# Mixture keys: groups of 24 components over a ring of 40 buffers, and another split of one subtraction between GpSimd and VectorE

## The edit

Groups have 24 components (8 a block, 24 in all) instead of 12. The two sets of 12 buffers become a ring of 20 pairs; four of its pairs lie in the tiles vals and h, whose contents are stored to HBM ahead of the stage and loaded again at its end. Of the 12 pairs of a group VectorE subtracts the maximum (kept as a minimum of negatives) in 5, spread over the group, and GpSimd in 7; GpSimd squares two pairs in 12 between its subtractions. The loops are unrolled. The exponential of the change of the minimum is written over its input, the zeros for the row buffers come from the tile scaled, and the copy of the last minimum falls away. In the diff the removed lines of the engines' programs are left out; they are the lines of the function above.

```diff
+                if spilled is not None:
+                    h_words, h_home, vals_home = spill
+                    sp.dma_start(h_home, h_words).then_inc(spilled, 16)
+                    sp.wait_ge(ones_set, 2)
+                    for first in range(0, NT, 4):
+                        for r in range(4):
+
+                            n = len(items) - NT + first + r
+                            sp.wait_ge(ring.free[n % 4], n // 4 + 1)
+                        sp.dma_start(vals_home[:, first * VW:(first + 4) * VW],
+                                     vals[:, first:first + 4, :].rearrange("p t e -> p (t e)")).then_inc(spilled, 16)
...
+                sp.wait_ge(spilled, 16 * 5)
...
-def mixture_keys(nc, k, sem, tab, keys, k_pieces, row_buffers):
-    G = 12
-    D = 6
-    SQUARES = (4, 6)
-    SQ = SQUARES[1] - SQUARES[0]
-    PART = 2
-    EXPS = D // PART + G - D
-    POOLS = (G - D) // PART
-    PARTS = G // PART
-    LATE = PARTS - 2
+def mixture_keys(nc, k, sem, tab, keys, k_pieces, row_buffers, h, vals, h_home, vals_home):
+    G = 24
     NG = C // G
     BLOCKS = 3
     W = N // 2
+    GROUPS = BLOCKS * NG
+    HALF = G // 2
+    PAIRS_ALL = GROUPS * HALF
+    OWN = 16
+    RING = OWN + 4
+    LENT = 8
+    LAG = 2
+    LEAD = 1
+    DVE_PAIRS = (0, 3, 5, 7, 10)
+    POOL_PAIRS = (6, 11)
+    POOL_AFTER = {2: 6, 8: 11}
+    SCALE_AT = HALF - 2
+    assert LENT == PAIRS_ALL % RING
-        buf = sb("buf", [P, 2, G, W])
+        buf = sb("buf", [P, OWN, 2, W])
         neg_max = sb("neg_max", [P, 2, W])
-        last_neg_max = sb("last_neg_max", [P, W])
-        zeros = sb("zeros", [P, ZERO_TILES, C])
-        drop, alpha, scaled, mixed = (sb(x, [P, W]) for x in ("drop", "alpha", "scaled", "mixed"))
+        drop, scaled = (sb(x, [P, W]) for x in ("drop", "scaled"))
+        h_words = h[:].rearrange("p t c -> p (t c)")
+        val_words = vals[:].rearrange("p t e -> p (t e)")
+        mixed = h_words[:, 2 * W:3 * W]
+        def pair(q):
+            s = q % RING
+            if s < LENT:
+                return buf[:, s]
+            if s >= LENT + 4:
+                return buf[:, s - 4]
+            if s == LENT + 3:
+                return h_words[:, 0:2 * W].rearrange("p (u w) -> p u w", u=2)
+            return val_words[:, (s - LENT) * 2 * W:(s - LENT + 1) * 2 * W].rearrange("p (u w) -> p u w", u=2)
...
+                def squares(q):
+                    if q >= PAIRS_ALL or by_pool(q):
                         return
+                    if q >= RING:
+                        act.wait_ge(summed, q - RING + 1)
+                    for u in range(2):
+                        nc.scalar.activation(pair(q)[:, u, :], keys[:, q // (C // 2), :], ACT.Square, scale=column(0, q, u),
+                                             bias=column(1, q, u)).then_inc(squared, 1)
+                def exps(q):
+                    if by_dve(q):
+                        act.wait_ge(off_dve, 2 * (dve_pairs_before(q) + 1))
+                        nc.scalar.activation(pair(q), pair(q), ACT.Exp, scale=-1.0).then_inc(exped, 1)
                         return
+                    act.wait_ge(off_pool, q - dve_pairs_before(q) + 1)
+                    for u in range(2):
+                        nc.scalar.activation(pair(q)[:, u, :], pair(q)[:, u, :], ACT.Exp, scale=-1.0,
+                                             bias=column(2, q, u)).then_inc(exped, 1)
+                def logarithm(ch):
+                    act.wait_ge(total_ready, (ch + 1) * NG + 1)
+                    if ch:
+                        act.wait_ge(pieces_ready, ch)
+                    nc.scalar.activation(mixed, total[((ch + 1) * NG - 1) % 2][:], ACT.Ln).then_inc(log_ready, 1)
+                for q in range(LEAD):
+                    squares(q)
+                for n in range(GROUPS + 1):
+                    for p in range(HALF):
+                        squares(n * HALF + p + LEAD)
+                        if (n - 1) * HALF + p >= LAG:
+                            exps((n - 1) * HALF + p - LAG)
+                        if n and p == 3:
                             act.wait_ge(dropped, n)
+                            nc.scalar.activation(drop[:], drop[:], ACT.Exp).then_inc(alpha_ready, 1)
+                        if n % NG == 1 and n > NG and p == 5:
+                            logarithm(n // NG - 1)
+                for q in range(PAIRS_ALL - LAG, PAIRS_ALL):
+                    exps(q)
+                logarithm(BLOCKS - 1)
             @block.vector
             def _(dve):
+                def minimum(n, j):
+                    q = n * HALF + j // 2
+                    wait_squared(dve, q, j % 2)
+                    if n or j:
+                        dve.wait_ge(lowered, n * G + j)
+                    if n >= 2 and j == G - 1:
+                        dve.wait_ge(dropped, n)
+                        dve.wait_ge(off_pool, (n - 1) * (HALF - len(DVE_PAIRS)))
+                        if n % NG == 1 and n > NG:
+                            dve.wait_ge(kept_ready, n // NG)
+                    if n and j == 0:
+                        dve.wait_ge(snapped, n)
+                    out = lowest[:] if j < G - 1 else neg_max[:, n % 2, :]
+                    if n % NG == 0 and j == 0:
+                        nc.vector.tensor_scalar(out, pair(q)[:, j % 2, :], column(2, q, j % 2), None, ALU.subtract).then_inc(lowered, 1)
                     else:
+                        nc.vector.scalar_tensor_tensor(out=out, in0=pair(q)[:, j % 2, :], scalar=column(2, q, j % 2),
                                                        in1=lowest[:] if j else snap[:],
                                                        op0=ALU.subtract, op1=ALU.min).then_inc(lowered, 1)
+                def take_off(q):
+                    for u in range(2):
+                        nc.vector.scalar_tensor_tensor(out=pair(q)[:, u, :], in0=pair(q)[:, u, :], scalar=column(2, q, u),
+                                                       in1=snap[:], op0=ALU.subtract, op1=ALU.subtract).then_inc(off_dve, 1)
+                nc.vector.memset(total[1][:], 0.0).then_inc(total_ready, 1)
+                for n in range(GROUPS + 1):
+                    if n:
                         dve.wait_ge(snapped, n)
+                    for p in range(HALF):
+                        if n and by_dve(p):
+                            take_off((n - 1) * HALF + p)
+                        if n < GROUPS:
+                            minimum(n, 2 * p)
+                            minimum(n, 2 * p + 1)
+                        if n and p == SCALE_AT:
                             dve.wait_ge(alpha_ready, n)
                             dve.wait_ge(total_ready, n)
+                            if n == 1:
+                                dve.wait_ge(filled, 16 * sum(rows.shape[0] for rows in row_buffers) // (ZERO_TILES * P))
+                            nc.vector.tensor_tensor(scaled[:], total[n % 2][:], drop[:], ALU.mult).then_inc(scaled_ready, 1)
+                    if n < GROUPS:
+                        dve.wait_ge(lowered, (n + 1) * G)
+                        if n:
+                            dve.wait_ge(off_dve, 2 * n * len(DVE_PAIRS))
+                        nc.vector.tensor_copy(snap[:], neg_max[:, n % 2, :]).then_inc(snapped, 1)
                 finish(dve, nc.vector, BLOCKS - 1)
             @block.gpsimd
             def _(pool):
+                def squares(n, p):
+                    q = n * HALF + p
+                    if q >= RING:
+                        pool.wait_ge(summed, q - RING + 1)
+                    before = pool_squares_before(q)
+                    for u in range(2):
+                        nc.gpsimd.tensor_scalar(pair(q)[:, u, :], keys[:, q // (C // 2), :], column(0, q, u), column(1, q, u),
+                                                ALU.mult, ALU.add).then_inc(pool_chain, 1)
+                    for u in range(2):
+                        pool.wait_ge(pool_chain, before + u + 1)
+                        nc.gpsimd.tensor_tensor(pair(q)[:, u, :], pair(q)[:, u, :], pair(q)[:, u, :], ALU.mult).then_inc(squared_pool, 1)
+                nc.gpsimd.memset(scaled[:], 0.0).then_inc(zeroed, 1)
+                for n in range(GROUPS + 1):
+                    if n:
+                        pool.wait_ge(lowered, n * G)
+                        if n > 1:
+                            pool.wait_ge(scaled_ready, n - 1)
+                        if (n - 1) % NG == 0:
+                            nc.gpsimd.memset(drop[:], -HUGE).then_inc(dropped, 1)
+                        else:
+                            nc.gpsimd.tensor_tensor(drop[:], neg_max[:, (n - 1) % 2, :], neg_max[:, n % 2, :], ALU.subtract).then_inc(dropped, 1)
+                    for p in range(HALF):
+                        q = (n - 1) * HALF + p
+                        if n and not by_dve(q):
+                            nc.gpsimd.tensor_tensor(pair(q), pair(q),
```

(178 more changed lines are left out.)

12 lines of the change are left out of this document (4 added, 8 removed).

## The program it belongs to

```python
x = tok_embed[idxs] ... # embedding, two linear layers, gelu
qkv = (x @ Wqkv + bqkv).reshape(b, n, H, D, 3)              # b=4, n=512, H=12, D=16
keys = jnp.transpose(k, (0, 2, 1, 3)).reshape(b, n, e)      # e=192
log_mix = jax.nn.log_softmax(mix_coef)
std = jnp.exp(0.5 * logvar)
z = (keys[:, :, :, None] - mean[None, None, :, :]) / std    # 192 means for each of 192 components
comp_lp = -0.5 * (z * z) - jnp.log(std) - 0.5 * LOG_2PI
key_mix = jax.nn.logsumexp(comp_lp + log_mix, axis=-1)
energy = jnp.einsum('bhqd,bhkd->bhqk', q, key_mix)
att = jax.nn.softmax(energy, axis=-1) / jnp.sqrt(e)
# then: an attention and a mixture of experts, a differential attention, and a second mixture of experts
```

## The kernel as it stood

| | |
|---|---|
| median of 3 runs | 3225.38 us (3224.79 to 3240.04) |
| profiled execution | 3236.03 us, span 3234.0 us |
| busy over the span | PE 82%, DVE 70%, ACT 57%, POOL 47% |
| page, slices 2 to 17 of 40 (81 us each) | DVE mostly 9 tenths, PE and ACT 8 to 9, POOL 8 |
| TensorE's granted clock in the windows of 100 us read from 200 to 1,400 us | 1.00 of full speed |

### Its profile

One profiled execution on the slowest core, in us unless ns is written; L12 is line 12 of the kernel. 1 busy time (PEld: TensorE's weight loads), 2 busy tenths in 40 slices (PEclk: granted clock), 3 DMA queues, 4 the chain that ended last, 5 costly groups with the idle time before them and its releaser, 6 DMA issues. The chain is left out here.

```text
span 3234.0 us, 40325 instructions
## 1 busy us (share of the span) xinstructions
PE 2655.9 (82%) x11832; PEld 1431.7 (44%) x11833; DVE 2249.6 (70%) x2942; ACT 1827.5 (57%) x2246; POOL 1526.6 (47%) x983
## 2 busy tenths in 40 slices
PE   7579889899988899879848974995699986559996
PEld 4333333333333333322234444995322221459996
DVE  2599999999999999967647634113777773666665
ACT  0389999999999999946714531222266661012221
POOL 2178888798888988830010100552101111026664
PEclk9789999999999999989968975997789997669997
DMA  2210000000000000012104204672422200248984
GB/s 89 80 41 0 0 0 0 0 10 0 0 0 0 10 0 0 0 38 58 36 13 108 69 9 125 155 158 61 129 46 47 47 3 2 83 108 198 201 198 126
DMA packets 110011, 181.83 MB, mean 56 GB/s; under 512 B 29402, under 2 KB 84504, under 8 KB 108176
## 3 DMA queue, kind: packets, MB, share of 16 engines
q1 hardware_dynamic: 80100, 149.77, 17.5%
q0 software_dynamic: 24320, 27.78, 4.8%
q10 hardware_dynamic: 5484, 2.96, 0.4%
HBM read 143.07 MB, written 38.73 MB: 56 GB/s over the span
## 5 line engine op out<-in xcount | busy, mean ns | idle before, releaser
L813 PE MATMUL mk_total<-mk_buf,ident 128*128 128x512 f32 x2304 | 1052.6, 604 | 159.2 <-ACT mk_buf L659 90.6
L813 PEld LDWEIGHTS mk_total<-mk_buf,ident 128*128 128x128 f32 x2304 | 423.7, 191 | 780.0 <-issue 435.0
L707 DVE SCALAR_TENSOR_TENSOR mk_lowest<-mk_buf,tab,mk_lowest 128x1024 f32<-128x1024 f32 x480 | 616.6, 1285 | 55.6 <-ACT mk_buf L648 32.8
L762 POOL TENSOR_TENSOR mk_buf<-mk_buf,mk_neg_max 128x2048 f32<-128x2048 f32 x144 | 652.4, 4563 | 0.0
L648 ACT ACTIVATE mk_buf<-keys,tab 128x1024 f32<-128x1024 f32 x480 | 565.6, 1227 | 1.9 <-PEq L526 1.9
L1187 DVE TENSOR_REDUCE a_top<-a_slot 128x2 f32<-128x1024 f32 (+3 forms) x384 | 419.5, 1120 | 146.6 <-PE a_slot L1047 101.4
L1129 ACT ACTIVATE a_pt<-a_score 128x512 f32<-128x512 f32 (+3 forms) x768 | 374.6, 562 | 179.8 <-PE a_ctx L1084 64.2
L718 DVE SCALAR_TENSOR_TENSOR mk_buf<-mk_buf,tab,mk_snap 128x1024 f32<-128x1024 f32 x288 | 366.9, 1275 | 4.6 <-DVE mk_snap L715 3.7
L1774 PE MATMUL m_e_hid<-m_e_xrT,m_e_w 96*128 96x128 f32 (+1 forms) x2880 | 347.4, 277 | 0.0
L1774 PEld LDWEIGHTS m_e_hid<-m_e_xrT,m_e_w 96*128 96x128 f32 (+1 forms) x2880 | 336.3, 192 | 6.8 <-issue 3.3
L655 ACT ACTIVATE mk_buf<-mk_buf 128x2048 f32<-128x2048 f32 x144 | 274.4, 1906 | 94.3 <-DVE mk_buf L718 94.3
(11 more groups left out here) (308 smaller groups left out, 3020.0 us busy)
## 6 DMA issues: line engine op xcount, KB each, us to landing
m_e_w<-in_moe_w SPq DMA_DIRECT2D x120, 576.0 KB
a_ks<-k_pieces SPq DMA_DIRECT2D x144, 64.0 KB, 2.7
a_qs<-q_pieces SPq DMA_DIRECT2D x132, 64.0 KB, 2.7
q_pieces<-p_piece SPq DMA_DIRECT2D x72, 96.0 KB, 1.8
a_ks<-k_pieces SPq DMA_DIRECT2D x36, 192.0 KB
a_qs<-q_pieces SPq DMA_DIRECT2D x33, 192.0 KB
m_sums<-mk_zeros SPq DMA_DIRECT2D x16, 384.0 KB, 4.7
k_pieces<-p_piece SPq DMA_DIRECT2D x64, 96.0 KB, 1.9
```

The costliest lines, as they stand in the source:

```text
L707: nc.vector.scalar_tensor_tensor(out=out, in0=buf[:, par, j, :], scalar=column(2, ch, g * G + j), in1=lowest[:] if j else snap[:], op0=ALU ...
L762: nc.gpsimd.tensor_tensor(part, part, neg_max[:, par, :].unsqueeze(1).to_broadcast([P, PART, W]), ALU.subtract).then_inc(off_pool, 1)
L813: mm = nc.tensor.matmul(total[par][:, w:w + 512], k["ident"][:], buf[:, par, j, w:w + 512], start=j == 0, stop=False)
```

## Timing with the edit

The kernel now needs 2.5% less time.

The changed kernel took 3150.9 us (median of 4 runs, 3144.86 to 3155.17) against 3228.65 us of the kernel before beside it: a ratio of 0.9752, 95% interval 0.9721 to 0.9783. The profiled execution fell from a span of 3234.0 to 3153.4 us, 80.6 less.

What follows compares the result with a forecast made beforehand. VectorE set the pace before; afterwards ScalarE just would. About 33 us plus 23 x 48.8 is 1155 against 1240, 85 less; about 15 and 5 given back, net 65: 3160 us, range 3125 to 3205.

Steps and rivals of the forecast that it cites:

- Three engines level near 47 us: Mixture stage, per 24 columns: VectorE 46 to 47 us with gaps, ScalarE 47.5, GpSimd 47.2, so three engines come out level.
- The period: Time per group of 24 columns in the mixture stage: put at 48.8 us, with ScalarE just setting it, against 51.8 before.
- absorbing such waits: Mixture stage: the ring of 20 pairs was to absorb most of the coupling between engines; no separate size given.
- The end: End of the mixture stage: seven GpSimd subtractions behind the last minimum instead of three, about 15 us; reloading h about 5.
- the 5 for h: End of the mixture stage: loading h again was to give back about 5 us.
- what TensorE's backlog hid: End of the mixture stage: an unsized deduction for TensorE's backlog, already inside the about 15 us for GpSimd's subtractions.
- The stores of h and vals: Ahead of the mixture stage: these stores should hide behind the projection and the tables; no cost counted.
- The way to the other side: Mixture stage: GpSimd delivers pairs late, ScalarE waits in order, period 53 us, 3257 us; slower overall was given 0.06.

## Looking back

### Why the prediction was right, and where it was off

**The main cause.** VectorE set the pace of the mixture stage, with 26.1 us for a group of 12 columns; the change takes VectorE work away until ScalarE sets it, at 47.2 us for 24 columns instead of 52.2. ScalarE is then busy 99.94 us of 100. Undoing parts shows the shares, on the new ring: with groups of 12 and VectorE and GpSimd subtracting 6 of 12 pairs each, the period for 24 columns was 51.1 us and the kernel took 3220.9 us; with 5 pairs for VectorE and 7 for GpSimd alone 49.4 us and 3178.7; with groups of 24 alone 48.9 us and 3172.1; with both 47.2 us and 3150.9. The ring with the unrolled loops and the new order is worth 1.0 us a period (52.2 to 51.1; its parts were not separated), half as many snapshots and scalings on VectorE 2.2 (51.1 to 48.9), the pair moved to GpSimd 1.7 (48.9 to 47.2). In the kernel with the pair moved and groups of 12 the full engine was GpSimd, busy 398.8 of 400 us against VectorE's 380.8; from there to groups of 24 the gain, 2.2 us again, fits the one difference of 2.37 us that GpSimd loses. So larger groups relieve two engines. Whether the old two sets of 12 buffers would have let the new split pay was not run.

**Three engines level near 47 us.** Right. The prediction counted 47.5 us of ScalarE and 47.2 of GpSimd, each from its busy share, with ScalarE just ahead; in the window from 500 to 600 us of the changed kernel they are busy 99.94 and 98.99 of 100. Adding and taking away single instructions at their measured means was enough. (The period before, 51.8 us in the prediction, spread the stage, its short first group included, over all 48 groups; it was 52.2 by the snapshots, with which the same working gives 47.9 and 47.5.) ScalarE's mean for the single exponential also follows a page: the Trainium skill, "ScalarE: Activation LUTs", section "What ACT_TABLE_LOAD costs", gives about 280 ns + 0.833 ns an element with one pointer bias, an estimate of 1133 ns for 1,024 elements. The trace agrees: 1133 ns is that mean in the kernel before, 1143 ns in the changed one.

**The period.** It was put at 48.8 us, 1.3 us above ScalarE's 47.5, because no engine had room to wait. This allowance was the largest term mis-sized: 47.2 was measured, worth (48.8 - 47.2) x 23 = 37 us. ScalarE had no wait at all in the trace from 600 to 1,000 us, where it had waited 27.8 us for VectorE's subtractions before. The prediction gave the ring the credit for absorbing such waits; the ring alone did not, for with groups of 12 and 6 pairs each on the same ring ScalarE still waited 21.4 us for GpSimd in that window.

**The end.** The prediction gave back 15 us for GpSimd's seven subtractions behind the last minimum and 5 for loading h again. The end grew by 33 us, and the step that failed is who ends last: GpSimd was done at about 1308 us and TensorE at 1332. TensorE began the last group's products only at 1289.1, behind the group before, and they took 41.4 us where those of 12 columns had taken 20.8. That is 21 us from the doubled group and 7 from the later begin; from TensorE's end to the next stage it took 17.5 us instead of 12.5, which agrees with the 5 for h (a guess in the prediction, from no row). The price could have been read from the kernel before: twice the products at its spacing of 0.43 us. The prediction named only what TensorE's backlog hid.

**The stores of h and vals.** The prediction had them hidden behind earlier work; the first minimum starts 2.0 us later, so nearly so.

**The way to the other side.** What the prediction feared most was GpSimd delivering late, with squares queued between its subtractions, and a period of 53 us. It did not happen, but it is real: with the ring cut from 20 to 18 pairs GpSimd waited 33.9 us in 400 for free slots, the period was 50.5 us and the kernel took 3229.7 us, no gain at all; with each pair of squares moved behind one more of GpSimd's subtractions, on the same 18 pairs, the period was 47.4 us and the kernel took 3150.7.

The two errors, 37 us too little gain and 13 us too little given back, partly cancel, and the later stages took 8 us longer in the profiled execution. The mechanism was right, but that the gain came out at 78 us against 65, and the time 9 us from the forecast, is in part luck.

### What to carry to other kernels

Where several engines share a stage, add up each one's work for a whole period from measured means, and expect the largest sum as the period if buffers and order leave slack, without a flat allowance for waits. Then look for the engine that is nearly full and has work for the next round queued between work of this one: a ring that is two pairs short at that place cost the whole gain here, and moving the instruction in its queue was as good as more buffers. Price the end of the stage by the engine with the longest last group, not by the one whose share was raised.

### What the runs showed of the hardware

A minimum on VectorE that directly follows the minimum whose result it reads starts later than one with another instruction in between. In the timeline of the kernel before, alternating minima and subtractions start 1.19 us apart, though each takes 1.28; three minima in a row take 4.15 us, so they start (4.15 - 1.28) / 2 = 1.43 us apart:

```profile
701.30 1.28 DVE L707 SCALAR_TENSOR_TENSOR mk_lowest<-mk_buf,tab,mk_lowest 128x1024 f32<-128x1024 f32 x1
702.49 1.27 DVE L718 SCALAR_TENSOR_TENSOR mk_buf<-mk_buf,tab,mk_snap 128x1024 f32<-128x1024 f32 x1
703.68 1.28 DVE L707 SCALAR_TENSOR_TENSOR mk_lowest<-mk_buf,tab,mk_lowest 128x1024 f32<-128x1024 f32 x1
704.88 1.28 DVE L718 SCALAR_TENSOR_TENSOR mk_buf<-mk_buf,tab,mk_snap 128x1024 f32<-128x1024 f32 x1
706.07 4.15 DVE L707 SCALAR_TENSOR_TENSOR mk_lowest<-mk_buf,tab,mk_lowest 128x1024 f32<-128x1024 f32 x3
```

In the changed kernel, whose loops are unrolled, five in a row take 6.85 us, 1.39 us apart:

```profile
709.73 6.85 DVE L728 SCALAR_TENSOR_TENSOR mk_lowest<-mk_buf,tab,mk_lowest 128x1024 f32<-128x1024 f32 x5
```

With 1.19 and 1.38 us VectorE's work for 24 columns was reckoned ahead for three kernels: 48.8 us with groups of 24 and 6 of 12 pairs, 51.4 with groups of 12 and 6 pairs, 49.2 with groups of 12 and 5 pairs. Periods of 48.9, 51.1 and 49.4 us were measured, the last in a kernel where GpSimd was the full engine. The Trainium skill, "VectorE: DVE Perf Modes", section "The DRAIN you can't avoid", found the same time for eight copies with a semaphore after each and with one after the last alone. No run here shows that comparison: all these instructions signal a semaphore, and the 0.2 us lie between one that follows directly on the one it waits for and one that does not.
